# Root by ScalarE with a Newton step, and large node groups alternating with small ones, in a graph attention layer

## The chip, the cores and the metric

One core of one Trainium2 chip. The metric is the device time of one execution in microseconds (us). Engines: PE (TensorE), DVE (VectorE), ACT (ScalarE), POOL (GpSimd), SP (SyncE, DMA issue only).

## The reference, cut to what matters

N = 6250 nodes with 256 features, E = 106250 edges sorted by target node `dst`, 8 heads of 32.

```python
x1 = layernorm(x)                       # first residual base
xn = layernorm(x1) * g1 + b1
q, k, v = xn @ Wq + bq, xn @ Wk + bk, xn @ Wv + bv
ep = edge_attr @ We + be                # 64 -> 32, the same for all heads
score = sum_d(q[dst] * (k[src] + ep)) * scale * edge_weight
attn = softmax of score over the edges of one dst
out = segment_sum(attn * v[src], dst) @ Wo + bo
r0 = x1 + alpha * out
r1 = x + r0 + beta * (gelu((layernorm(r0) * g2 + b2_ln) @ W1 + b1_ff) @ W2 + b2_ff)
result = r1 + layernorm(r1) @ Wf.T + bf
```

Each layernorm divides by the square root of the variance plus 1e-5. Everything is float32.

## The kernel before

The node stage (to about 240 us) computes k, v and q of all nodes into tables in DRAM, and sorts the nodes by degree. The 6250 nodes are put into 49 groups of 128 with similar degree; `RANKED` (line 37) holds the slots per group, from 38 down to 9, that is the largest degree allowed in it. A slot is one edge for each of 128 nodes. `ORDER` (line 39) says in which order the groups are worked: the two smallest first, then from the largest down, so the last one has 11 slots. `CAP` are the slots in that order.

The window stage (from about 240 us) does the edge work. The slots of a group are cut into chunks of up to 6 (`chunk_sizes`, line 50); the 863 slots make 165 chunks. The parts, each a queue of its own engine in an order written out by hand:

- POOL loads the edges of a group (`edges`, L849), its nodes (`nodes`, L859), and then gathers k and v row by row of each slot with one indirect DMA per slot (`gather`, L870) into a ring of 54 slots. A gather into occupied ring places waits for PE's sums of the old ones (`agg_done`). `edges(v)` waits for the last use of one of 3 edge buffers, `nodes(v)` for one of 7 node buffers: `residual1` and the query copy of group v-7. Behind the first chunk of group w+2 stand `power(w)` (L877), which raises the variances of loop w to -0.5, and `scatter(w-5)` (L881), which writes the finished rows out.
- DVE runs loops w = 0 to 53. In loop w: four short operations of the softmax of group w (L1211 to L1229); `attention(w-1)` (L1256), which waits for PE's last sums of group w-1; `output(w-5)` (L1313); the first chunk of group w+1; `shifts(w)` (L1306); then the weighing (L1238) of group w's chunks, with `residual1(w-3)` (L1271), `residual0(w-1)` (L1264) and the statistics between them; `variances(w)` (L1299), the inverse (L1249), and the other chunks of group w+1. A chunk is three sweeps: key plus edge term (L1176), times query (L1188), sum per head (L1196).
- ACT in loop w: the query copy of w+1 (L1090), the exponent (L1083), copies of transposed edges (`efT_copy`, L1066), `norms(w)` (L1102) and their copy (L1109), Gelu of group w-2 in two parts (L1119), and `table_back` (L1124), one Exp on a single column, so that the table of Exp is loaded before it is needed. Behind it come the edge copies of the chunks from the fourth on.
- PE in loop w: transposes of edges (L923), `block_out(w-3)` (L997), which waits for `out_done`, i.e. `output` of the same DVE loop; attention's output projection, the sums of each chunk (L944, two matmuls per slot, which wait for the weighing), the turn of the norms (L971), `last_layer(w-4)` (L1005) and `hidden(w-2)` (L986) in two halves, the second behind the second chunk's sums; then, alternating, the edge term (`spread`, L934) of the later chunks of w+1 and the sums of the later chunks of w.

Loops 49 to 53 only drain the layers behind the attention. A last stage (`general_stage`) takes groups that overflow their slots; here it has nothing to do.

Of the kernel before, what the change touches and what calls it, by code (L numbers as in the profile page):

```python
# [12 lines left out]
P = 128  # L13
# [24 lines left out]
       17, 17, 17, 16, 16, 16, 16, 16, 15, 15, 15, 15, 14, 14, 14, 14, 13, 13, 13, 12, 12, 11, 11, 9)  # L38
ORDER = [NW - 1, NW - 2, *range(NW - 2)]
CAP = tuple(RANKED[r] for r in ORDER)  # L40
# [667 lines left out]
def window_stage(nc, t, keep):  # L708

    with ExitStack() as ctx:  # L710
        sb, ps, sem = declare(ctx, nc)
        ident = keep["ident"]
        EDB, NDB, EWB, RSB = 3, 7, 3, 3
        ring = sb("ring", [P, SLOTS, 2 * D])
# [22 lines left out]
        veps, rstd, shift = sb("o_veps", [P, 2]), sb("o_rstd", [P, 2]), sb("o_shift", [P, 2])  # L737
        half = sb("o_half", [P, 2])
        norm = sb("norm", [P, 2, D])
        normT = sb("normT", [P, 2, KC, P])  # L740
        hT = sb("hT", [P, FC, P])
        out = [sb(f"o_out{i}", [P, D]) for i in range(2)]

# [11 lines left out]
        we_in, w_in, we_zero, b1_ps, wprep = sem("we_in"), sem("m_w_in"), sem("we_zero"), sem("b1_ps"), sem("m_wprep")  # L755
        slot_made, slot_done, half_made, fill_done = sem("slot_made"), sem("slot_done"), sem("half_made"), sem("fill_done")
        turned, copied, ep_ps = sem("turned"), sem("copied"), sem("ep_ps")
# [4 lines left out]
        stat0_done, stat1_done, veps_done = sem("stat0_done"), sem("stat1_done"), sem("m_veps_done")  # L762
        rstd_done, shift_done, norm_done = sem("m_rstd_done"), sem("m_shift_done"), sem("norm_done")
        h_ps, gelu_done, wf_ps, out_done = sem("h_ps"), sem("gelu_done"), sem("wf_ps"), sem("out_done")
        out_dma = [sem(f"out_dma{i}") for i in range(2)]

# [74 lines left out]
        def _(pool):  # L841
# [32 lines left out]

            def power(w):
                pool.wait_ge(veps_done, w)
                nc.gpsimd.tensor_tensor(rstd[:], veps[:], half[:], ALU.pow).then_inc(rstd_done, 1)  # L877

            def scatter(y):
                pool.wait_ge(out_done, y + 1)  # L880
                pool.indirect_dma_start(t["out"][:, :],  # L881
                                        bass.IndirectOffsetOnAxis(ap=keep["nid"][:, y:y + 1].bitcast(U32), axis=0),
                                        out[y % 2][:], None).then_inc(out_dma[y % 2], 16)

# [4 lines left out]
            nc.gpsimd.iota(slot_i[:], [[1, MAXC]], base=0, channel_multiplier=0).then_inc(slot_made, 1)  # L889
            nc.gpsimd.memset(half[:], -0.5).then_inc(half_made, 1)  # L890
            pool.wait_ge(half_made, 1)
            known, powered = 2, 0
            for g in range(G):
                while known < NW and FIRST[known] - 3 <= g:
                    edges(known)
                    nodes(known)
                    known += 1
                gather(g)
                if FIRST[powered + 3] == g:
                    powered += 1  # L900
                    power(powered)
                    if inside(powered - LAG):
                        scatter(powered - LAG)
            for w in range(powered + 1, LAST):
                if inside(w - LAG):
                    scatter(w - LAG)
                if stats(w):
                    power(w)
            for i in range(2):
                pool.wait_ge(out_dma[i], 16 * len(range(i, NW, 2)))  # L910

# [147 lines left out]
        def _(act):  # L1059
# [62 lines left out]
            def table_back():  # L1122

                nc.scalar.activation(warm[:], keep["has"][:, 0:1], ACT.Exp)  # L1124

            act.wait_ge(slot_made, 1)
            nc.scalar.activation(slot[:], slot_i[:], ACT.Copy).then_inc(slot_done, 1)
# [12 lines left out]
            for w in range(LAST):  # L1140
# [18 lines left out]
                if inside(w - 2):  # L1159
                    gelu(w - 2, 0)  # L1160
                    gelu(w - 2, 1)
                    table_back()
                for g in todo[3:]:
# [3 lines left out]
        def _(dve):  # L1167
# [125 lines left out]
            def variances(w):  # L1293
                if w in use_norm:
                    dve.wait_ge(norm_done, NORMS[w + 1])
                dve.wait_ge(stat0_done, 2 * min(w, NW))
                if w >= 3:
                    dve.wait_ge(stat1_done, 2 * min(w - 2, NW))
                nc.vector.tensor_scalar(veps[:], mv[:, :, 1], EPS, None, ALU.add).then_inc(veps_done, 1)  # L1299

            def shifts(w):

                if w > 2:
                    dve.wait_ge(norm_done, NORMS[w])
                dve.wait_ge(rstd_done, shifts_before(w) + 1)
                nc.vector.scalar_tensor_tensor(out=shift[:], in0=mv[:, :, 0], scalar=-1.0, in1=rstd[:],  # L1306
                                               op0=ALU.mult, op1=ALU.mult).then_inc(shift_done, 1)

            def output(y):
                if y >= 2:  # L1310
                    dve.wait_ge(out_dma[y % 2], 16 * (y // 2))
                dve.wait_ge(wf_ps, y + 1)
                nc.vector.tensor_tensor(out[y % 2][:], p_v[:, 0:D], res1[y % RSB][:], ALU.add).then_inc(out_done, 1)  # L1313

# [383 lines left out]
```

## Time and profile before

| | |
|---|---|
| median of 3 runs | 1649.6 us (1649.39 to 1649.81) |
| the profiled execution | 1645.58 us, its span 1643.8 us |
| PE busy | 1355.9 us (82%) |
| DVE busy | 1364.8 us (83%) |
| POOL busy | 1130.5 us (69%) |
| ACT busy | 589.6 us (36%) |
| gathers (L870) | 863, 953 ns each, 259.8 us of issue time before them |
| granted TensorE clock | 0.943 of full speed over the span |

POOL's busy share leaves out the issue time between two indirect DMAs, in which it can do nothing else. Times of an operation overlap with the next one's by up to 0.1 us, so a sum of busy times is not quite an elapsed time. A loop of the window stage is told by its first softmax operation (L1211): loop 2 starts at 342.9 us, loop 10 at 608.9, loop 35 at 1284.6, loop 40 at 1400.0, loop 48 at 1572.4.

### The profile page before, as it was taken

To read this page: it belongs to the slowest core of one execution; us is meant where nothing else is said; L and a number is where in the kernel's file an instruction comes from. 1 tells how busy PE (TensorE), PEld (TensorE's weight loads), DVE (VectorE), ACT (ScalarE), POOL (GpSimd) and SP (SyncE) were. 2 spreads that over 40 slices of the span, in tenths; PEclk is the share of its full clock that TensorE was granted. 3 is DMA by queue.
4 is the path that set the end of the run, shared out by engine and by line. 5 is a ranking of instruction groups with operands and counts; after the bars stand their busy time and mean duration, and the time that the engine had idled before them with its cause. 6 is when DMAs were issued, how large, how long until landed. Compare 5 with 4: busy or idle time off the path is not lost. (4 is left out here: it accounts for less than half of the span.)

```text
span 1643.8 us, 21456 instructions
## 1 busy us (share of the span) xinstructions
PE 1355.9 (82%) x7371; PEld 1119.9 (68%) x7371; DVE 1364.8 (83%) x1799; ACT 589.6 (36%) x1353; POOL 1130.5 (69%) x1284
## 2 busy tenths in 40 slices
PE   4676873667988889888888888988988999999985
PEld 2343643556877767777777777877777787877874
DVE  4778642899999999989898989898898899888851
ACT  7732221121323323333333333333433434344442
POOL 3864347757777777777777777777777777777611
PEclk9988995778999999999999999999999999999997
DMA  5764349757777777777777777776776777676500
GB/s 179 239 226 149 145 179 310 229 162 222 220 230 217 215 221 219 216 219 215 218 218 222 211 218 212 218 223 205 218 219 205 215 219 213 208 208 205 163 7 14
DMA packets 110971, 330.78 MB, mean 201 GB/s; under 512 B 21934, under 2 KB 31151, under 8 KB 110735
## 3 DMA queue, kind: packets, MB, share of 16 engines
q0 software_dynamic: 83744, 286.48, 57.7%
q1 hardware_dynamic: 27118, 42.92, 7.3%
q8 instruction: 61, 1.00, 0.2%
q14 instruction: 48, 0.39, 0.1%
HBM read 290.79 MB, written 38.54 MB: 200 GB/s over the span
## 5 line engine op out<-in xcount | busy, mean ns | idle before, releaser
L870 POOL DMA_INDIRECT ring<-kv_table,edge x863 | 822.2, 953 | 272.8 <-issue 259.8
L944 PE MATMUL m_agg<-ring,ident 128*128 128x256 f32 x1726 | 417.7, 391 | 34.2 <-DVE ring L1238 33.9
L944 PEld LDWEIGHTS m_agg<-ring,ident 128*128 128x128 f32 x1726 | 324.3, 195 | 79.7 <-DVE ring L1238 39.6
L1176 DVE TENSOR_TENSOR ring<-ring,m_ep 128x1536 f32<-128x1536 f32 (+3 forms) x165 | 253.9, 1539 | 62.0 <-DMA ring<-kv_table,edge 58.2
L1188 DVE TENSOR_TENSOR ring<-ring,m_x 128x1536 f32<-128x1536 f32 (+3 forms) x165 | 255.5, 1549 | 15.1 <-ACT m_x L1083 4.9
L1196 DVE TENSOR_REDUCE score<-ring 128x48 f32<-128x1536 f32 (+3 forms) x165 | 255.4, 1548 | 8.9
L1238 DVE TENSOR_TENSOR ring<-ring,m_x 128x1536 f32<-128x1536 f32 (+3 forms) x158 | 240.9, 1535 | 3.6 <-ACT m_x L1083 3.6
L997 PE MATMUL m_v<-w,hT 128*128 128x256 f32 x784 | 188.5, 395 | 50.7 <-DVE o_out L1313 50.7
L934 PE MATMUL m_ep<-we,efT 99*128 99x96 f32 (+3 forms) x1184 | 169.1, 284 | 52.5 <-ACT efT L1066 38.2
L997 PEld LDWEIGHTS m_v<-w,hT 128*128 128x128 f32 x784 | 149.9, 196 | 79.7 <-DVE o_out L1313 60.0
L934 PEld LDWEIGHTS m_ep<-we,efT 99*128 99x128 f32 (+2 forms) x1184 | 154.8, 200 | 69.4 <-ACT efT L1066 52.5
L986 PEld LDWEIGHTS m_h<-normT,w 128*128 128x128 f32 x1568 | 186.1, 192 | 18.0 <-issue 15.6
L986 PE MATMUL m_h<-normT,w 128*128 128x128 f32 x1568 | 195.4, 278 | 0.0
L1119 ACT ACTIVATE hT<-m_h,b 128x128 f32<-128x128 f32 x392 | 111.7, 367 | 230.8 <-PE m_h L986 230.8
L923 PE MATMUL m_turn<-ident,edge 128*99 128x128 f32 (+2 forms) x592 | 98.9, 287 | 45.6 <-ACT normT L1109 31.5
L1066 ACT ACTIVATE efT<-m_turn 99x512 f32<-99x512 f32 (+2 forms) x165 | 90.3, 547 | 102.6 <-PE m_turn L923 102.6
L923 PEld LDWEIGHTS m_turn<-ident,edge 128*99 128x99 f32 (+2 forms) x592 | 76.5, 169 | 60.9 <-issue 25.7
L388 PE MATMUL n_pkv<-wn,xT 128*128 128x512 f32 x196 | 104.5, 659 | 14.1 <-DVE kv L476 13.8
L1109 ACT ACTIVATE normT<-m_turn 128x512 f32<-128x512 f32 (+1 forms) x51 | 29.6, 580 | 187.0 <-PE m_turn L971 187.0
L1094 ACT ACTIVATE attT<-m_turn 128x256 f32<-128x256 f32 x49 | 18.8, 383 | 196.7 <-PE m_turn L952 196.7
L476 DVE TENSOR_TENSOR kv<-n_pkv,bias 128x512 f32<-128x512 f32 x49 | 33.7, 688 | 48.1 <-PE n_pkv L388 43.9
L881 POOL DMA_INDIRECT out<-o_out,nid x49 | 51.1, 1044 | 31.4 <-DVE o_out L1313 23.6
(164 smaller groups left out, 1613.8 us busy)
## 6 DMA issues: line engine op xcount, KB each, us to landing
node_table<-nt SPq DMA_DIRECT2D x49, 384.0 KB, 3.0
ring<-kv_table,edge POOLq DMA_INDIRECT x863, 3.7
kv_table<-kv SPq DMA_DIRECT2D x49, 256.0 KB, 2.6
x<-in_x SPq DMA_DIRECT2D x7, 896.0 KB, 6.5
w<-in_W SPq DMA_DIRECT2D x2, 1024.0 KB
blk<-in_dst,blk_no POOLq DMA_INDIRECT x50, 4.0
edge<-in_edges,ptr_i POOLq DMA_INDIRECT x49, 5.0
nd<-node_table,nid POOLq DMA_INDIRECT x49, 5.1
```

The costliest lines, as they stand in the source:

```text
L388: last = pe.matmul(pkv[n % 2][:], xT[n % XTB][:, c], wn[:, c, 0:2 * D], start=c == 0, stop=c == KC - 1)
L870: pool.indirect_dma_start(ring[:, PLACE[g] + i, :], None, t["kv"][:, :], bass.IndirectOffsetOnAxis(ap=edge[v % EDB][:, s0 + i, ED + 1:ROW] ...
L923: m = pe.transpose(p_turn[0:n, j * P:(j + 1) * P], flat[:, j * TURN:j * TURN + n], ident[:])
L934: m = pe.matmul(p_ep[g % 2][:, third * DH:third * DH + cols], efT[g % 2][0:n, j], we3[0:n, j % 2, 0:cols], start=j % 2 == 0, stop=j % 2 == ...
L944: m = pe.matmul(p_agg[:, 0:D], ident[:], ring[:, PLACE[g] + i, D:2 * D], start=s0 + i == 0, stop=s0 + i == CAP[v] - 1)
L986: m = pe.matmul(p_h[part][:, i * P:(i + 1) * P], w1[:, c, f * P:(f + 1) * P], normT[:, 0, c], start=c == 0, stop=c == KC - 1)
L997: pe.matmul(p_v[:, 0:D], hT[:, f], w2[:, f], start=f == 0, stop=False)
L1119: m = nc.scalar.activation(hT[:, f], p_h[part][:, i * P:(i + 1) * P], ACT.Gelu, bias=b1[:, f:f + 1])
L1176: nc.vector.tensor_tensor(a, a, p_ep[g % 2][:, 0:k * DH].rearrange("p (k d) -> p k d", d=DH).unsqueeze(2).broadcast_to([P, k, H, DH]), ALU.add
L1188: nc.vector.tensor_tensor(a, a, p_q.unsqueeze(1).broadcast_to([P, k, D]), ALU.mult).then_inc(pr_done, 1)
L1196: nc.vector.tensor_reduce(score[v % 2][:, s0:s0 + k], heads(ring[:, PLACE[g]:PLACE[g] + k, 0:D]), AX.X, ALU.add).then_inc(red_done, 1)
L1238: nc.vector.tensor_tensor(a, a, exps(v)[:, s0:s0 + k].unsqueeze(3).broadcast_to([P, k, H, DH]), ALU.mult).then_inc(wv_done, 1)
```

## The change

- `ORDER`: still the two smallest groups first; then the eight largest, each followed by one of the eight smallest of the rest (slots 38, 11, 26, 12, 25, 12, 24, 13, 23, 13, 22, 13, 22, 14, 21, 14), then the others from 21 down to 14. The last group has 14 slots.
- `power` is gone from POOL. ACT gets `deviation(w)`, a Sqrt of the variances, behind the second Gelu part and ahead of `table_back`. DVE's `shifts(w)` becomes five operations instead of one: with s the root and y = 1/s it forms y(1.5 - 0.5 v y y), one Newton step, and then the shift. Each waits for the one before.
- `scatter(y)` stands one group later in POOL's queue, behind the first chunk of group y+8.
- 4 edge buffers for 3, 6 node buffers for 7, 3 output buffers for 2.

```diff
--- before.py
+++ after.py
@@ -36,7 +36,7 @@
 
 RANKED = (38, 26, 25, 24, 23, 22, 22, 21, 21, 21, 20, 20, 20, 19, 19, 19, 19, 19, 18, 18, 18, 18, 18, 17, 17,
        17, 17, 17, 16, 16, 16, 16, 16, 15, 15, 15, 15, 14, 14, 14, 14, 13, 13, 13, 12, 12, 11, 11, 9)
-ORDER = [NW - 1, NW - 2, *range(NW - 2)]
+ORDER = [NW - 1, NW - 2, *(r for i in range(8) for r in (i, NW - 3 - i)), *range(8, NW - 10)]
 CAP = tuple(RANKED[r] for r in ORDER)
 MAXC = max(CAP)
 GS = 27
@@ -710,7 +710,7 @@
     with ExitStack() as ctx:
         sb, ps, sem = declare(ctx, nc)
         ident = keep["ident"]
-        EDB, NDB, EWB, RSB = 3, 7, 3, 3
+        EDB, NDB, EWB, RSB, OB = 4, 6, 3, 3, 3
         ring = sb("ring", [P, SLOTS, 2 * D])
         edge = [sb(f"edge{i}", [P, max(CAP[i::EDB]), ROW]) for i in range(EDB)]
         nd = [sb(f"nd{i}", [P, 3, D]) for i in range(NDB)]
@@ -735,11 +735,11 @@
         res1 = [sb(f"res1_{i}", [P, D]) for i in range(RSB)]
         bn, mv = sb("o_bn", [P, 2, 6]), sb("o_mv", [P, 2, 2])
         veps, rstd, shift = sb("o_veps", [P, 2]), sb("o_rstd", [P, 2]), sb("o_shift", [P, 2])
-        half = sb("o_half", [P, 2])
+        sd, inv_sd, sq, vsq = sb("o_sd", [P, 2]), sb("o_inv_sd", [P, 2]), sb("o_sq", [P, 2]), sb("o_vsq", [P, 2])
         norm = sb("norm", [P, 2, D])
         normT = sb("normT", [P, 2, KC, P])
         hT = sb("hT", [P, FC, P])
-        out = [sb(f"o_out{i}", [P, D]) for i in range(2)]
+        out = [sb(f"o_out{i}", [P, D]) for i in range(OB)]
 
         p_turn = ps("m_turn", [P, 512])
         p_ep = [ps(f"m_ep{i}", [P, 512]) for i in range(2)]
@@ -753,16 +753,16 @@
...
-        out_dma = [sem(f"out_dma{i}") for i in range(2)]
+        out_dma = [sem(f"out_dma{i}") for i in range(OB)]
...
@@ -872,42 +872,31 @@
                                                 ap=edge[v % EDB][:, s0 + i, ED + 1:ROW].bitcast(U32), axis=0)
                                             ).then_inc(kv_in[g % INFLIGHT], 16)
 
-            def power(w):
-                pool.wait_ge(veps_done, w)
-                nc.gpsimd.tensor_tensor(rstd[:], veps[:], half[:], ALU.pow).then_inc(rstd_done, 1)
-
             def scatter(y):
                 pool.wait_ge(out_done, y + 1)
                 pool.indirect_dma_start(t["out"][:, :],
                                         bass.IndirectOffsetOnAxis(ap=keep["nid"][:, y:y + 1].bitcast(U32), axis=0),
-                                        out[y % 2][:], None).then_inc(out_dma[y % 2], 16)
+                                        out[y % OB][:], None).then_inc(out_dma[y % OB], 16)
 
             edges(0)
             nodes(0)
             edges(1)
             nodes(1)
             nc.gpsimd.iota(slot_i[:], [[1, MAXC]], base=0, channel_multiplier=0).then_inc(slot_made, 1)
-            nc.gpsimd.memset(half[:], -0.5).then_inc(half_made, 1)
-            pool.wait_ge(half_made, 1)
-            known, powered = 2, 0
+            known, stored = 2, 0
             for g in range(G):
                 while known < NW and FIRST[known] - 3 <= g:
                     edges(known)
                     nodes(known)
                     known += 1
                 gather(g)
-                if FIRST[powered + 3] == g:
-                    powered += 1
-                    power(powered)
-                    if inside(powered - LAG):
-                        scatter(powered - LAG)
-            for w in range(powered + 1, LAST):
-                if inside(w - LAG):
-                    scatter(w - LAG)
-                if stats(w):
-                    power(w)
-            for i in range(2):
-                pool.wait_ge(out_dma[i], 16 * len(range(i, NW, 2)))
+                if FIRST[stored + LAG + 3] == g:
+                    scatter(stored)
+                    stored += 1
+            for y in range(stored, NW):
+                scatter(y)
+            for i in range(OB):
+                pool.wait_ge(out_dma[i], 16 * len(range(i, NW, OB)))
 
         @block.tensor
         def _(pe):
@@ -1123,6 +1112,11 @@
 
                 nc.scalar.activation(warm[:], keep["has"][:, 0:1], ACT.Exp)
 
+            def deviation(w):
+
+                act.wait_ge(veps_done, w)
+                nc.scalar.activation(sd[:], veps[:], ACT.Sqrt).then_inc(sd_done, 1)
+
             act.wait_ge(slot_made, 1)
             nc.scalar.activation(slot[:], slot_i[:], ACT.Copy).then_inc(slot_done, 1)
             query(0)
@@ -1159,6 +1153,8 @@
                 if inside(w - 2):
                     gelu(w - 2, 0)
                     gelu(w - 2, 1)
+                if stats(w):
+                    deviation(w)
                     table_back()
                 for g in todo[3:]:
                     efT_copy(g)
@@ -1291,8 +1287,6 @@
                 nc.vector.bn_aggr(mv[:, 1], bn[:, 1]).then_inc(stat1_done, 1)
 
             def variances(w):
-                if w in use_norm:
-                    dve.wait_ge(norm_done, NORMS[w + 1])
                 dve.wait_ge(stat0_done, 2 * min(w, NW))
                 if w >= 3:
                     dve.wait_ge(stat1_done, 2 * min(w - 2, NW))
@@ -1300,17 +1294,28 @@
 
             def shifts(w):
 
+                n = shifts_before(w)
+                dve.wait_ge(sd_done, w - 1)
+                nc.vector.reciprocal(inv_sd[:], sd[:]).then_inc(rstd_done, 1)
+                dve.wait_ge(rstd_done, 4 * n + 1)
+                nc.vector.tensor_tensor(sq[:], inv_sd[:], inv_sd[:], ALU.mult).then_inc(rstd_done, 1)
+                dve.wait_ge(rstd_done, 4 * n + 2)
+                nc.vector.scalar_tensor_tensor(out=vsq[:], in0=sq[:], scalar=-0.5, in1=veps[:],
+                                               op0=ALU.mult, op1=ALU.mult).then_inc(rstd_done, 1)
+                dve.wait_ge(rstd_done, 4 * n + 3)
                 if w > 2:
                     dve.wait_ge(norm_done, NORMS[w])
-                dve.wait_ge(rstd_done, shifts_before(w) + 1)
+                nc.vector.scalar_tensor_tensor(out=rstd[:], in0=vsq[:], scalar=1.5, in1=inv_sd[:],
+                                               op0=ALU.add, op1=ALU.mult).then_inc(rstd_done, 1)
+                dve.wait_ge(rstd_done, 4 * n + 4)
                 nc.vector.scalar_tensor_tensor(out=shift[:], in0=mv[:, :, 0], scalar=-1.0, in1=rstd[:],
                                                op0=ALU.mult, op1=ALU.mult).then_inc(shift_done, 1)
 
             def output(y):
-                if y >= 2:
-                    dve.wait_ge(out_dma[y % 2], 16 * (y // 2))
+                if y >= OB:
+                    dve.wait_ge(out_dma[y % OB], 16 * (y // OB))
                 dve.wait_ge(wf_ps, y + 1)
-                nc.vector.tensor_tensor(out[y % 2][:], p_v[:, 0:D], res1[y % RSB][:], ALU.add).then_inc(out_done, 1)
+                nc.vector.tensor_tensor(out[y % OB][:], p_v[:, 0:D], res1[y % RSB][:], ALU.add).then_inc(out_done, 1)
 
             nc.vector.memset(we3[:], 0.0).then_inc(we_zero, 1)
             nc.vector.memset(ones[:], 1.0).then_inc(fill_done, 1)
```

## Rows read from the trace of the kernel before

**Rows 1.** Timeline of POOL, three places: start us, us, engine, line.

```profile
244.44 1.02 POOL L849 DMA_INDIRECT edge<-in_edges,ptr_i  x1 [8.87 <-POOLq L120]
...
899.55 0.95 POOL L870 DMA_INDIRECT ring<-kv_table,edge  x1 [0.30 <-issue]
...
901.44 1.04 POOL L881 DMA_INDIRECT out<-o_out,nid  x1 [0.20 <-issue]
902.79 0.98 POOL L870 DMA_INDIRECT ring<-kv_table,edge  x1 [0.30 <-issue]
...
1555.51 1.01 POOL L881 DMA_INDIRECT out<-o_out,nid  x1 [0.30 <-issue]
```

**Rows 2.** Stretches: length, busy us of PE, PEld, DVE, ACT, POOL, clock, DMA.

```profile
342.90:608.90 266.00, 222.30 (x1271) 193.05 (x1271) 250.68 (x261) 81.82 (x185) 196.40 (x205) 0.95 0.71 213
608.90:1284.60 675.70, 592.71 (x3441) 510.77 (x3442) 619.65 (x737) 242.81 (x553) 518.47 (x549) 0.98 0.72 217
...
1400.00:1572.40 172.40, 158.12 (x934) 136.15 (x934) 150.73 (x213) 71.10 (x168) 118.01 (x126) 1.00 0.62 184
```

**Rows 3.** Waits of DVE in stretches from 342.9, 608.9 (two) and 1284.6.

```profile
DVE ring L1176 <- DMA ring<-kv_table,edge: 4.7, 6, 1.5
...
DVE ring L1176 <- DMA ring<-kv_table,edge: 34.0, 26, 4.0
DVE att L1256 <- PE m_agg L944: 4.1, 7, 1.4
...
DVE att L1256 <- PE m_agg L944: 22.6, 13, 2.8
```

**Rows 4.** Groups by line, DVE and ACT: busy us, mean ns, idle before.

```profile
L1176 DVE TENSOR_TENSOR ring<-ring,m_ep 128x1536 f32<-128x1536 f32 (+3 forms) x165 | 253.9, 1539 | 62.0 <-DMA ring<-kv_table,edge 58.2
...
L1249 DVE RECIPROCAL inv<-den 128x8 f32<-128x8 f32 x48 | 9.8, 204 | 0.7
...
L1124 ACT ACT_TABLE_LOAD x49 | 62.9, 1283 | 0.9
```

**Rows 5.** Timeline of DVE in a loop of 14 slots, to the next attention.

```profile
1422.54 0.28 DVE L1211 TENSOR_TENSOR score<-score,ews 128x112 f32<-128x112 f32 x1
1422.85 0.27 DVE L1217 SCALAR_TENSOR_TENSOR score<-pen,score 128x112 f32<-128x112 f32 x1
...
1425.51 0.48 DVE L1256 SCALAR_TENSOR_TENSOR att<-m_agg,has,inv 128x256 f32<-128x256 f32 x1 [1.69 <-PE m_agg L944]
...
1428.11 1.75 DVE L1188 TENSOR_TENSOR ring<-ring,m_x 128x1536 f32<-128x1536 f32 x1
...
1431.64 0.15 DVE L1306 SCALAR_TENSOR_TENSOR o_shift<-o_mv,o_rstd 128x2 f32<-128x2 f32 x1
1431.71 1.75 DVE L1238 TENSOR_TENSOR ring<-ring,m_x 128x1536 f32<-128x1536 f32 x1
...
1447.99 0.48 DVE L1256 SCALAR_TENSOR_TENSOR att<-m_agg,has,inv 128x256 f32<-128x256 f32 x1 [1.68 <-PE m_agg L944]
```

**Rows 6.** Timeline of PE in the same loop.

```profile
1433.51 2.86 PE L944 MATMUL m_agg<-ring,ident 128*128 128x256 f32 x12
...
1437.58 0.65 PE L923 MATMUL m_turn<-ident,edge 128*99 128x128 f32 x4 [0.78 <-ACT normT L1109]
```

**Rows 7.** Timeline of ACT: exponent (group of 14), copy (group of 19).

```profile
1426.07 0.25 ACT L1083 ACTIVATE m_x<-score 128x112 f32<-128x112 f32 x1
...
839.15 0.60 ACT L1066 ACTIVATE efT<-m_turn 99x512 f32<-99x512 f32 x1
```

**Rows 8.** Timeline at the end: DVE in loop 48, ACT in loop 50.

```profile
1579.19 1.75 DVE L1238 TENSOR_TENSOR ring<-ring,m_x 128x1536 f32<-128x1536 f32 x1 [3.62 <-ACT m_x L1083]
...
1607.05 1.28 ACT L1124 ACT_TABLE_LOAD   x1
1608.35 0.20 ACT L1124 ACTIVATE warm<-has 128x1 f32<-128x1 f32 x1
1608.45 1.08 ACT L1102 ACTIVATE norm<-res,o_shift,o_rstd 128x256 f32<-128x256 f32 x2
```

More of the change, by code:

```diff
@@ L755, in window_stage @@
         we_in, w_in, we_zero, b1_ps, wprep = sem("we_in"), sem("m_w_in"), sem("we_zero"), sem("b1_ps"), sem("m_wprep")
-        slot_made, slot_done, half_made, fill_done = sem("slot_made"), sem("slot_done"), sem("half_made"), sem("fill_done")
+        slot_made, slot_done, fill_done = sem("slot_made"), sem("slot_done"), sem("fill_done")
         turned, copied, ep_ps = sem("turned"), sem("copied"), sem("ep_ps")
@@ L762, in window_stage @@
         stat0_done, stat1_done, veps_done = sem("stat0_done"), sem("stat1_done"), sem("m_veps_done")
-        rstd_done, shift_done, norm_done = sem("m_rstd_done"), sem("m_shift_done"), sem("norm_done")
+        sd_done, rstd_done, shift_done, norm_done = sem("sd_done"), sem("m_rstd_done"), sem("m_shift_done"), sem("norm_done")
         h_ps, gelu_done, wf_ps, out_done = sem("h_ps"), sem("gelu_done"), sem("wf_ps"), sem("out_done")
-        out_dma = [sem(f"out_dma{i}") for i in range(2)]
+        out_dma = [sem(f"out_dma{i}") for i in range(OB)]
         WPREP = KC + 3
```

## Prediction

> **What bounds the kernel now.** I first read the stretches view of the window stage, then the waits of DVE, then one loop in order of time. A loop w of this stage works on group w (weighing and summing its `mine` slots m) and already scores group w+1 (its `todo` slots t). Before the change POOL sets the pace: a gather costs 0.95 us plus 0.30 of issue, 1.25 us, and POOL goes from one to the next with hardly a stall from 244.44 to the last scatter beside gathers at 1555.51 [rows 1]. DVE is close behind. In the 25 loops with groups of 21 to 16 slots (608.9 to 1284.6, 675.7 us, 27.0 per loop) DVE waits only 34.0 us for landed gathers and 4.1 us for PE's sums [rows 2, 3]; from 1284.6 on, with groups of 15 to 11 slots, it waits no longer for gathers but 22.6 us for PE's sums [rows 3]. So three engines lie within a few per cent of each other, and relief of POOL can return what DVE waits for gathers, no more: 4.7 + 34.0 = 38.7 us.
>
> **What a DVE loop costs.** In the 25 loops the slots sum to 452 (m) and 446 (t). DVE sweeps each scored slot three times and each weighed slot once, 1.75 us for six slots in every sweep that stands here (0.292 a slot) [rows 5]; with the shorter chunks in it, a sweep has a mean of 1.539 us for 863/165 = 5.23 slots, so a scored slot costs 3 x 1.539/5.23 = 0.883 us [rows 4]. The working time is 675.7 - 34.0 - 4.1 and some 2 us of smaller waits = 635.6 us; the slots take 446 x 0.883 + 452 x 0.292 = 525.8; the rest is 4.4 us per loop. D = 4.4 + 0.292m + 0.883t. Test on the first 8 loops (m 201, t 184): 256.4 us, and the trace has 266.0, with 4.7 of it waits for gathers and about 5 smaller ones [rows 2, 3].
>
> **What a PE loop costs.** DVE's attention of group w-1 waits for PE's last sums of w-1, and PE's block output waits for the output that DVE writes just behind it. The engines are locked once per loop. In a loop of 14 and 14 slots DVE's attention starts at 1425.51, PE's first sums at 1433.51 (right behind the first weigh of 1431.71), the next attention at 1447.99: 8.0 + 14.5 = 22.5 us, where D is only 20.9 [rows 5, 6]. Twelve summing matmuls are 2.86 us, two per slot, 0.48 us per slot [rows 6]. So C = 22.5 + 0.48(m - 14); if the next group has only two chunks, a turn (0.65) and a spread of about 0.8, together 1.4 us, leave the chain [rows 6]. A loop lasts as long as the larger of D and C, plus waits for gathers.
>
> **The change, part by part.**
> (a) POOL's power goes. From the gather at 899.55 to the one at 902.79 are 3.24 us; gather 1.25 and scatter 1.35 (901.44 to 902.79) leave 0.64 us for the power [rows 1]. Some 46 of them lie before the last gather: 30 us of POOL. POOL also no longer stops for the variances. I take all 34.0 us of gather waits in the 25 loops as gone: POOL then needs 22 x 1.25 + 0.1 = 27.6 us for a group of 19 and DVE 26.7 + 0.8 = 27.5. The four power waits of the drained end are hidden by PE there.
> (b) DVE gets a reciprocal and three [128x2] operations, each waiting for the one ahead, right between the first chunk and the first weigh. Nearest rows: 204 ns for a reciprocal [rows 4], 0.15 us for the shift [rows 5]. Sum 0.20 + 3 x 0.15 = 0.65, plus a semaphore gap each: 1422.54 + 0.28 to 1422.85 is 0.03 [rows 5], so 0.8 us. Bounds: 0.07 each if they overlapped as the shift and the weigh behind it do (1431.64, 1431.71 [rows 5]), 0.3 in all; 1.1 with gaps of 0.1. I take 0.8, since each does depend on its predecessor. It is on DVE's path, and also on PE's, since the first sums wait for the first weigh. So D and C both grow by 0.8: in the 25 loops 20.0 us, in the 5 behind them (to 1400.0) 4.0.
> (c) ACT gets the root, and with Gelu on one side and Exp on the other each window already pays two table loads, of 1283 ns each [rows 4]. I bound the load of the root between 0 (if it shared a table) and one more of 1.28 us, and take 1.28 + 0.2 = 1.5 us, as two different functions do load twice now. Queued behind it on ACT are the query copy, the exponent, and for groups of four or more chunks a copy that PE's last spread and sums wait for. In the 14-slot loop the exponent starts at 1426.07 and ends near 1426.3, the product that needs it at 1428.11: 1.8 us of slack, so hidden [rows 5, 7]. In loops of 19 and 20 slots the copy follows straight on the warm-up (839.15); PE then has some 0.7 us to spare, so up to 0.8 us in each of 8 loops; I take 2 us in all (0 to 6) [rows 7].
> A page of the Trainium skill speaks against this edit: "ScalarE: Activation LUTs", section "What ACT_TABLE_LOAD costs", has each switch at 1283 ns plus a drain of about 1380. The trace agrees with the load, but shows no such drain: the warm-up at 1608.35 starts 0.02 us after the load of 1607.05 ends [rows 8].
> (d) The order. Loops 10 to 39 (608.9 to 1400.0) of before recur with the same groups as 18 to 47. Before, loops 2 to 9 took 266.0 us and 40 to 47 took 172.4, together 438.4 [rows 2]. They are replaced by 16 alternating ones. The light ones (m,t) = (11,26), (12,25), (12,24), (13,23), (13,22) twice, (14,21) twice are bound by D + 0.8: 31.4 + 30.8 + 29.9 + 29.3 + 56.8 + 55.6 = 233.8. The heavy ones, m = 38, 26, 25, 24, 23, 22, 22, 21 with t = 11 to 14, have a D + 0.8 of only 190.4 in sum, but C + 0.8 of 33.4 + 27.7 + 27.2 + 28.1 + 27.6 + 27.1 + 27.1 + 26.7 = 224.9. Total 458.7, so **+20.3**. The reason: DVE's heavy work (scoring) comes one loop ahead of PE's heavy work (summing), and with alternating sizes the maxima of both are paid in turn.
> (e) Buffers. The fourth edge buffer and third output buffer cost nothing on an engine; the edge load's wait is relaxed. With 6 node buffers the node load of v waits for the first residual of loop v-3; POOL then still has the rest of two loops (some 45 us) before group v is scored. I take 0.
> (f) The end. The last group has 14 slots, not 11: 3 x (0.29 + 0.48) = 2.3. The exponent of the last loop comes late already (DVE idle 3.62 before 1579.19) [rows 8]: +1.5. In the drained loops the norm starts right on the warm-up (1608.45): +1.5 and, with half a us of slack, +1.0; the last shift +0.8 [rows 8]. Sum 7.
>
> **Sum.** 25 loops: -34.0 + 20.0 = -14.0; five: +4.0; the paired ones +20.3; ACT +2; the end +7: **+19.3**. The profiled execution is 1645.6 us (span 1643.8), so 1664.9; against the median of 1649.6, **1669** us.
>
> **Rivals.**
> 1. The pairs do smooth the load: PE catches up in the light loops and DVE never waits for it in heavy ones. Then they cost D, 34.5 us less: 1634 us. For it: PE is idle at times in every loop. Against: the lock per loop, seen at 14 slots. Point of decision: DVE's wait for PE's sums in heavy loops, about 4 us or none. 0.17.
> 2. The Newton chain is nearly free (0.3 us a loop): 0.5 x 47 = 24 less, 1645 us. For it the overlap of independent small operations, against it the dependence. 0.12.
> 3. The node buffer becomes the bound: POOL, held at the node load, keeps DVE waiting for gathers as now. None of the 34.0 us comes back: 1703 us; half of them, 1686. It decides when the node load's wait for the residual lasts longer than POOL's lead. For it: without the power POOL runs up to this wait. 0.11.
> 4. POOL stays the bound in pace even so, since 1.25 us per gather is unchanged: a group of 19 takes 27.6, of 21 30.1 us. These are DVE's new times within 0.3 us; it gives the forecast again and is no case apart.
> 5. A switch holds ACT for twice the time of its load [rows 4], 1.28 us more around the root: the product in loops of 14 and 15 slots then waits 1 us (5 loops), the copy in 8 loops 1.3, the end three times 1.3. That is 19 us more, 1688 us. Against it: the warm-up that starts right behind its load [rows 8]. 0.03. This is what the Trainium skill, "ScalarE: Activation LUTs", "What ACT_TABLE_LOAD costs", would lead to.
>
> **How the numbers follow.** The forecast has 0.57. Its own range is 1655 to 1683 (Newton 0.65 to 1.1 us, heavy loops within 1 us each). The range for 8 in 10 goes to most of rival 2 and half of rivals 1 and 3: 1640 to 1687. Anything within 0.2% (3.3 us) of the median is what a measurement of this kernel cannot tell from no change. Faster by more than that: rival 1 and a part of 2, 0.20. Same: 0.08, from rival 2 and a half-true rival 1. Slower: 0.72.
>
> **What would show it.** The wait of DVE for gathers falls from 38.7 us to under 10; its wait for PE's sums rises, with some 4 us in each of the first heavy loops; four small operations stand ahead of the first weigh, 0.8 us in all; a third table load of 1283 ns per window; a POOL that stalls on PE's sums or the residual rather than never. I would be wrong most of all if PE's chain in a heavy loop were shorter than 27 us, or if DVE still waited for gathers.

## The result and the profile after

The changed kernel takes **1663.8 us** (median of 5 runs, 1659.4 to 1666.2), against 1649.6 before (median of 5 runs, 1648.3 to 1650.8): a ratio of **1.0081, 95% interval 1.0066 to 1.0097**, so slower by 0.8%. The forecast was 1669. The profiled execution took 1662.85 us, its span 1661.1 against 1643.8: +17.3 us, where the sum said +19.3; the medians are 14.2 us apart. Executions of the changed kernel spread over 7 us, so a stretch is known to a few us at best. Lines 1172, 1184, 1234 and 1252 are what 1176, 1188, 1238 and 1256 were.

The stretches view of the changed kernel: the 16 alternating loops, the 25 loops of 21 to 16 slots, the five behind them, and the end. The columns are those of [rows 2].

```profile
337.60:799.70 462.10, 401.43 (x2209) 345.90 (x2210) 410.59 (x537) 178.58 (x390) 319.18 (x337) 0.91 0.69 205
799.70:1461.40 661.70, 592.16 (x3466) 511.90 (x3466) 633.48 (x838) 277.13 (x603) 488.63 (x515) 0.99 0.73 217
1461.40:1579.40 118.00, 105.55 (x624) 91.33 (x624) 107.96 (x161) 53.21 (x117) 73.13 (x77) 1.00 0.61 178
1579.40:1661.10 81.70, 53.73 (x262) 42.22 (x260) 19.32 (x68) 34.19 (x67) 5.92 (x7) 0.82 0.03 10
```

Before, the same work stood at 438.4 (266.00 + 172.40), 675.70, 115.4 and 71.4 us [rows 2]. DVE's busy time in the 25 loops rises by 13.8 us while the stretch gets 14.0 shorter: waits have been exchanged for work. The waits of DVE, first in the alternating loops, then in the 25:

```profile
DVE att L1252 <- PE m_agg L933: 34.5, 8, 6.9
DVE res L1260 <- PE m_h L950: 3.6, 5, 1.2
...
DVE att L1252 <- PE m_agg L933: 8.3, 10, 2.3
```

No wait for a gather is left in either (4.7 and 34.0 before [rows 3]); the wait for PE's sums has one entry per heavy group, eight in all. POOL stood before only for a few waits, 11.2 us for PE's sums (10.4 of them at once, at 355.9) and 2.9 for the variances, until its last gather. Now it stands 16.7 us for the sums, and for the first residual:

```profile
POOL nd L859 <- DVE res L1267: 54.0, 19, 10.4
```

A heavy loop (26 slots weighed, 12 scored) on DVE, from one attention to the next: 26.8 us, where [rows 5] had 22.5 for 14 slots. The new operations step by 0.19 to 0.24 us each, except that the weigh starts 0.08 behind the shift, since it does not depend on it.

```profile
403.14 0.48 DVE L1252 SCALAR_TENSOR_TENSOR att<-m_agg,has,inv 128x256 f32<-128x256 f32 x1
...
408.94 0.15 DVE L1299 RECIPROCAL o_inv_sd<-o_sd 128x2 f32<-128x2 f32 x1
409.13 0.16 DVE L1301 TENSOR_TENSOR o_sq<-o_inv_sd 128x2 f32<-128x2 f32 x1
409.32 0.20 DVE L1303 SCALAR_TENSOR_TENSOR o_vsq<-o_sq,o_veps 128x2 f32<-128x2 f32 x1
409.56 0.16 DVE L1308 SCALAR_TENSOR_TENSOR o_rstd<-o_vsq,o_inv_sd 128x2 f32<-128x2 f32 x1
409.76 0.16 DVE L1311 SCALAR_TENSOR_TENSOR o_shift<-o_mv,o_rstd 128x2 f32<-128x2 f32 x1
409.84 1.75 DVE L1234 TENSOR_TENSOR ring<-ring,m_x 128x1536 f32<-128x1536 f32 x1
...
429.93 0.48 DVE L1252 SCALAR_TENSOR_TENSOR att<-m_agg,has,inv 128x256 f32<-128x256 f32 x1 [4.18 <-PE m_agg L933]
```

PE in the same loop works without a gap from 419.20 on; its last 14 slots are what DVE's attention waits for, after it had finished scoring the 12 slots of the next group:

```profile
419.20 2.76 PE L933 MATMUL m_agg<-ring,ident 128*128 128x256 f32 x12
421.79 1.95 PE L975 MATMUL m_h<-normT,w 128*128 128x128 f32 x16
423.58 6.21 PE L933 MATMUL m_agg<-ring,ident 128*128 128x256 f32 x28
```

ACT's groups by line have three kinds of table load, for the root (L1118), the warm-up (L1113, L1124 in [rows 4]) and Gelu (L1108):

```profile
L1118 ACT ACT_TABLE_LOAD x51 | 65.4, 1283 | 0.9
L1113 ACT ACT_TABLE_LOAD x51 | 65.4, 1283 | 0.9
L1108 ACT ACT_TABLE_LOAD x49 | 62.9, 1283 | 0.9
```

### The profile page after: what moved, and what is told of

Its sections match the earlier page's. It is cut to its first block and busy times, and to the rows that moved or that the text cites. A ratio compares the mean times of both kernels' runs of the same rounds, so it can differ in the third digit from the quotient of the medians.

```text
span 1661.1 us, 21711 instructions
## 1 busy us (share of the span) xinstructions
PE 1378.8 (83%) x7371; PEld 1138.1 (69%) x7371; DVE 1395.1 (84%) x2003; ACT 667.4 (40%) x1459; POOL 1081.6 (65%) x1232
## 5 line engine op out<-in xcount | busy, mean ns | idle before, releaser
L933 PE MATMUL m_agg<-ring,ident 128*128 128x256 f32 x1726 | 412.2, 389 | 27.6 <-DVE ring L1234 27.6
L986 PE MATMUL m_v<-w,hT 128*128 128x256 f32 x784 | 200.4, 413 | 40.8 <-DVE o_out L1318 40.8
L923 PE MATMUL m_ep<-we,efT 99*128 99x96 f32 (+2 forms) x1184 | 174.8, 291 | 63.4 <-ACT efT L1055 53.1
L923 PEld LDWEIGHTS m_ep<-we,efT 99*128 99x128 f32 (+1 forms) x1184 | 160.2, 205 | 79.3 <-ACT efT L1055 65.1
L986 PEld LDWEIGHTS m_v<-w,hT 128*128 128x128 f32 x784 | 158.3, 207 | 75.5 <-DVE o_out L1318 52.5
L1108 ACT ACTIVATE hT<-m_h,b 128x128 f32<-128x128 f32 x392 | 111.7, 368 | 234.9 <-PE m_h L975 234.9
L912 PE MATMUL m_turn<-ident,edge 128*99 128x128 f32 (+2 forms) x592 | 104.8, 299 | 44.6 <-ACT normT L1098 30.9
L912 PEld LDWEIGHTS m_turn<-ident,edge 128*99 128x99 f32 (+2 forms) x592 | 80.4, 178 | 59.6 <-issue 24.6
L388 PE MATMUL n_pkv<-wn,xT 128*128 128x512 f32 x196 | 105.2, 663 | 13.8 <-DVE kv L476 13.6
L859 POOL DMA_INDIRECT nd<-node_table,nid x49 | 46.3, 946 | 63.2 <-DVE res L1267 54.0
```

The lines of the kernel that those rows point to most:

```text
L388: last = pe.matmul(pkv[n % 2][:], xT[n % XTB][:, c], wn[:, c, 0:2 * D], start=c == 0, stop=c == KC - 1)
L912: m = pe.transpose(p_turn[0:n, j * P:(j + 1) * P], flat[:, j * TURN:j * TURN + n], ident[:])
L923: m = pe.matmul(p_ep[g % 2][:, third * DH:third * DH + cols], efT[g % 2][0:n, j], we3[0:n, j % 2, 0:cols], start=j % 2 == 0, stop=j % 2 == ...
L933: m = pe.matmul(p_agg[:, 0:D], ident[:], ring[:, PLACE[g] + i, D:2 * D], start=s0 + i == 0, stop=s0 + i == CAP[v] - 1)
L986: pe.matmul(p_v[:, 0:D], hT[:, f], w2[:, f], start=f == 0, stop=False)
L1108: m = nc.scalar.activation(hT[:, f], p_h[part][:, i * P:(i + 1) * P], ACT.Gelu, bias=b1[:, f:f + 1])
```

## The experiments

The theory to be tested: the alternating order costs, the Newton step costs, POOL's relief gives back about as much as the latter, and the end is a loss of its own. Each time stands against the kernel before as timed beside it. "Order" below is the list of groups alone. The old order has no room for a fourth edge buffer (each of its buffers needs more slots, and 832 bytes of a partition were left for an output buffer of 1024), so runs in the old order have 3 edge, 7 node and 3 output buffers; the run with seven node buffers shows what that choice is worth.

**The order alone**, in the kernel before.

```diff
-ORDER = [NW - 1, NW - 2, *range(NW - 2)]
+ORDER = [NW - 1, NW - 2, *(r for i in range(8) for r in (i, NW - 3 - i)), *range(8, NW - 10)]
```

> The kernel before with the new order of the groups alone (POOL's power, 3 edge, 7 node and 2 output buffers stay). Theory (one lock per loop between DVE and PE, so that the larger of scoring-heavy DVE loops and summing-heavy PE loops is paid): the sixteen alternating loops cost about 446 to 455 us where their counterparts in the old order cost 438.4, DVE waits some 4 us for PE's sums behind each of the eight heavy groups, and the longer last group adds 2; together 10 to 20 us slower than before. Rival (alternating sizes smooth the load, and the slowdown of the changed kernel comes from the root alone): within 3 us of before, or faster.

Measured: 1655.4 against 1646.3 us, ratio 1.0051 (1.0034 to 1.0067). The 16 alternating loops and DVE's waits in them:

```profile
340.80:799.50 458.70, 396.67 (x2216) 342.30 (x2216) 400.32 (x474) 154.55 (x358) 332.59 (x348) 0.92 0.68 202
...
DVE att L1256 <- PE m_agg L944: 35.8, 8, 6.5
DVE res L1264 <- PE m_h L961: 7.5, 6, 1.5
DVE ring L1176 <- DMA ring<-kv_table,edge: 4.4, 2, 2.3
```

The order costs 458.7 - 438.4 = 20.3 us in these loops by itself, with no Newton step in it, more than the 446 to 455 us expected. The 30 loops behind them give 6.8 us back (784.3 against 791.1), for DVE waits there 27.2 us for gathers instead of 34.0; presumably POOL gets ahead in the alternating loops. So the whole kernel loses only 8 to 9 us, less than the 10 to 20 expected. The end (1583.8 to 1655.0) takes 71.2 us against 71.4, though its last group has 14 slots instead of 11: the three slots cost nothing.

**The root alone**, in the old order.

```diff
-ORDER = [NW - 1, NW - 2, *(r for i in range(8) for r in (i, NW - 3 - i)), *range(8, NW - 10)]
+ORDER = [NW - 1, NW - 2, *range(NW - 2)]
-        EDB, NDB, EWB, RSB, OB = 4, 6, 3, 3, 3
+        EDB, NDB, EWB, RSB, OB = 3, 7, 3, 3, 3
```

> Root on ACT, Newton step on DVE, old order of the groups, 3 edge, 7 node and 3 output buffers (a fourth edge buffer has no room in the old order, where it must hold 38, 26, 25 and 24 slots at once). Theory (the order cost what the order alone showed, 9 us or 0.5%; the Newton chain costs DVE 0.8 us a loop and takes back what DVE waited for gathers): DVE's gather waits fall from 38.7 to under 8 us, DVE's own work grows by 38, the drained end is some 8 us longer: 1648 to 1658 us where before is 1650, ratio 1.000 to 1.006. Rival (the root is the whole of the slowdown, the order's cost is hidden once POOL is relieved): ratio 1.007 to 1.010.

Measured: 1650.7 against 1650.7 us, ratio 0.9997 (0.9983 to 1.001). Its first eight loops take 266.4 us. The stretches behind them, in the bounds of [rows 2] except that the second holds both late ones:

```profile
604.30:1267.90 663.60, 592.23 (x3460) 511.83 (x3459) 633.37 (x837) 277.00 (x602) 502.06 (x529) 0.98 0.74 222
1267.90:1566.30 298.40, 264.30 (x1544) 227.03 (x1544) 263.82 (x405) 137.50 (x302) 185.15 (x195) 0.99 0.61 179
1566.30:1649.10 82.80, 56.36 (x288) 45.12 (x286) 18.31 (x67) 35.17 (x71) 5.92 (x7) 0.82 0.03 10
```

The 25 loops gain 12.1 us, the late ones lose 10.6 (298.4 against 287.8) and the end 11.4. What POOL gives back in the middle is paid away behind it, and the root by itself comes out at nothing. (The stretches of this one execution add up to +5.3 us of span, with the start of loop 2 5.0 us earlier; the ratio of all runs says zero.) What is left of the changed kernel's loss, 1.0081 over 0.9997, comes with the order.

**Without the Newton step**: the reciprocal of the root is used as it is, so this kernel leaves the refinement out and is less exact.

```diff
-                nc.vector.tensor_tensor(sq[:], inv_sd[:], inv_sd[:], ALU.mult).then_inc(rstd_done, 1)
-                nc.vector.scalar_tensor_tensor(out=vsq[:], in0=sq[:], scalar=-0.5, in1=veps[:],
...
-                nc.vector.scalar_tensor_tensor(out=rstd[:], in0=vsq[:], scalar=1.5, in1=inv_sd[:],
...
+                nc.vector.reciprocal(rstd[:], sd[:]).then_inc(rstd_done, 1)
+                dve.wait_ge(rstd_done, n + 1)
```

> The changed kernel in its new order, with the Newton step left out: DVE takes the reciprocal of ACT's root and uses it as it is, so three small DVE operations per loop are gone (the result is less exact). Theory (the chain of dependent small operations is on the path of DVE and of PE): 3 x 0.19 us in 47 loops, 22 to 29 us faster than the changed kernel, that is 8 to 15 us faster than before. Where POOL's pace sets in again (groups of 19 need 27.6 us there) up to a third of it is lost. Rival (the small operations hide behind others, 0.07 us each): 0 to 10 us faster than the changed kernel.

Measured: 1636.8 against 1646.3 us, ratio 0.9936 (0.9913 to 0.9959).

```profile
338.20:793.40 455.20, 398.35 (x2212) 344.43 (x2212) 402.76 (x489) 178.20 (x390) 320.25 (x336) 0.92 0.71 208
793.40:1557.90 764.50, 694.56 (x4085) 601.78 (x4084) 727.36 (x907) 328.10 (x718) 562.10 (x592) 0.99 0.73 216
1557.90:1633.70 75.80, 50.57 (x262) 39.58 (x260) 16.89 (x53) 34.08 (x67) 5.92 (x7) 0.86 0.03 11
```

Three operations of 0.16 to 0.20 us busy cost 6.9 us in the alternating loops (462.1) and 15.2 in the 30 others (779.7). The 5.9 us at the end (81.7) are mostly something else. The last output and the last operation of all, in the changed kernel, then here:

```profile
1643.52 0.42 DVE L1318 TENSOR_TENSOR o_out<-m_v,res 128x256 f32<-128x256 f32 x1 [5.18 <-PE m_v L995]
...
1656.57 0.27 DVE L1565 MEMSET g_num<- 128x256 f32 x1
```

```profile
1618.55 0.42 DVE L1310 TENSOR_TENSOR o_out<-m_v,res 128x256 f32<-128x256 f32 x1 [5.46 <-PE m_v L995]
...
1631.61 0.27 DVE L1557 MEMSET g_num<- 128x256 f32 x1
```

From the start of loop 48 to the last output it takes 64.1 us there and 60.6 here. 3.2 of this is a lower clock of PE in that one profile, as the kernel with seven node buffers below, with the step in it, needs 60.9: the step costs 0.3 us. The other 2.4 us lie behind the last operation (4.3 against 1.8 us to the end of the span), where none of this work is done. By the ratios, 1.0081 against 0.9936, the step costs 24 us in all. **The same in the old order** (3 edge, 7 node buffers) asks whether the order and the step add up:

> Old order, 3 edge, 7 node, 3 output buffers, root on ACT, reciprocal on DVE used as it is, no Newton step (less exact). Against the run of the root alone in the old order it has three small DVE operations fewer per loop. Theory: 3 x 0.19 us in 47 loops are worth at most 27 us, but POOL's pace (27.6 us for a group of 19, against 26.9 of DVE) now sets in again in the old order, where POOL never gets ahead: 15 to 25 us faster than with the Newton step, 10 to 20 us faster than before. Rival (the small operations overlap in the old order): less than 8 us.

Measured: 1630.8 against 1650.7 us, ratio 0.9877 (0.9855 to 0.9899). The step costs 1.2% in the old order (0.9997 against 0.9877) and 1.45% in the new (1.0081 against 0.9936); the order costs 0.6% without the step and 0.8% with it. They add up within the intervals.

**Three edge and seven node buffers** in the changed kernel (the second line of the diff above, alone).

> The changed kernel in its new order with 3 edge and 7 node buffers again. Theory (POOL's 54 us of waits for the node buffer lie in the slack of its lead): those waits go to the ring or to the edge buffer instead, the time stays within 3 us of the changed kernel. Rival (the sixth-buffer wait delays gathers that DVE needs): the gather waits of DVE that are left (20.9 us in the profile of the changed kernel, most of them before the first loop) shrink and the kernel is 5 us or more faster.

Measured: 1661.6 against 1650.7 us, ratio 1.007 (1.0049 to 1.009), not to be told from the changed kernel's 1.0081; the alternating loops take 462.1 us in both. Against the root alone it differs by the order only, and that is 0.7%. POOL's waits between 300 and 1560 us:

```profile
POOL edge L849 <- DVE ring L1172: 30.3, 17, 5.0
POOL ring L870 <- PE m_agg L933: 29.0, 14, 12.7
```

The 54.0 us at the node buffer are gone and others stand in their place. POOL has that time to spare.

**The end on POOL again**: the changed kernel, with the power back on POOL from loop 48 on, where there are no gathers left to disturb, and no root or warm-up on ACT and neither reciprocal nor Newton step on DVE there.

```diff
+                if y + LAG >= TAIL and stats(y + LAG):
+                    power(y + LAG)
...
-                if stats(w):
+                if stats(w) and w < TAIL:
                     deviation(w)
...
+                if w - 1 >= TAIL:
+                    dve.wait_ge(pow_done, w - TAIL)
```

> The changed kernel, but from loop 48 on the inverse root is POOL's power again, as before the change, and ACT makes no root and no warm-up there; all else, order and Newton step of the other loops too, as changed. Theory (in the drained loops the root waits on ACT behind Gelu and holds up DVE's shift and residual, and PE with them): from the start of loop 48 to the end it takes 72 to 75 us instead of 81.7, so the kernel is 6 to 10 us faster than the changed one, ratio to before 1.002 to 1.005. Rival (the longer end comes from the 14 slots of the last group): 0 to 3 us faster.

Measured: 1655.0 against 1649.7 us, ratio 1.0043 (1.0026 to 1.0059), clear of the changed kernel's interval. In order of time, ACT in the changed kernel, where the norm of a drained loop stands behind Gelu, root and warm-up, two loads among them:

```profile
1615.42 1.28 ACT L1118 ACT_TABLE_LOAD   x1
1616.72 0.20 ACT L1118 ACTIVATE o_sd<-o_veps 128x2 f32<-128x2 f32 x1
1616.94 1.28 ACT L1113 ACT_TABLE_LOAD   x1
1618.34 1.08 ACT L1091 ACTIVATE norm<-res,o_shift,o_rstd 128x256 f32<-128x256 f32 x2
```

PE in the changed kernel, then in this one:

```profile
1617.52 0.59 PE L987 MATMUL m_v<-res,ident 128*128 128x256 f32 x2
1619.47 0.66 PE L960 MATMUL m_turn<-ident,norm 128*128 128x128 f32 x4 [1.36 <-ACT norm L1091]
...
1623.22 6.31 PE L975 MATMUL m_h<-normT,w 128*128 128x128 f32 x32
```

```profile
1618.43 0.59 PE L999 MATMUL m_v<-res,ident 128*128 128x256 f32 x2
1618.86 0.60 PE L972 MATMUL m_turn<-ident,norm 128*128 128x128 f32 x4
...
1621.84 3.84 PE L987 MATMUL m_h<-normT,w 128*128 128x128 f32 x32
...
1580.30:1651.20 70.90, 48.39 (x262) 38.93 (x260) 16.44 (x52) 19.75 (x49) 9.02 (x11) 0.89 0.03 12
```

With the power on POOL, PE turns the norm without a gap; with the root on ACT it idles 1.36 us. The end is 70.9 us, what it was before. By the ratios about half of the measured loss lay there, some 6 us.

The 32 hidden matmuls take 3.84 us with the power on POOL and 6.31 in the changed kernel, but the gap alone does not decide this. The kernel with seven node buffers has the same queues and the same gap at this place, and here PE is as fast:

```profile
1621.60 0.66 PE L960 MATMUL m_turn<-ident,norm 128*128 128x128 f32 x4 [1.36 <-ACT norm L1091]
...
1624.62 3.84 PE L975 MATMUL m_h<-normT,w 128*128 128x128 f32 x32
```

**The root and the inverse on ACT in one**, as exp(-0.5 ln v), in the old order: no warm-up, and DVE has only its shift.

```diff
-                nc.scalar.activation(sd[:], veps[:], ACT.Sqrt).then_inc(sd_done, 1)
+                nc.scalar.activation(sd[:], veps[:], ACT.Ln).then_inc(ln_done, 1)
+                act.wait_ge(ln_done, w)
+                nc.scalar.activation(rstd[:], sd[:], ACT.Exp, scale=-0.5).then_inc(sd_done, 1)
...
-                    table_back()
```

> Old order, 3 edge, 7 node, 3 output buffers; ACT makes the whole inverse root as exp(-0.5 ln v), two operations on 2 columns behind Gelu, and the warm-up Exp behind it is left out; DVE has the single shift operation of before, POOL no power. Theory (POOL's relief is worth what DVE waits for gathers, if nothing is added to DVE): gather waits of 38.7 us mostly vanish, 20 to 35 us faster than before. If logarithm and exponent lie in different table sets, a third load of 1283 ns shows per loop and the end is some 3 us longer. Rival (POOL's gathers still set the pace, the power was only 0.64 us of 27): no more than 10 us faster.

Measured: 1627.5 against 1650.7 us, ratio **0.9857** (0.9832 to 0.9883). The stretch of the 25 loops:

```profile
606.70:1259.60 652.90, 587.58 (x3462) 509.12 (x3461) 617.90 (x738) 276.47 (x603) 494.70 (x520) 0.99 0.75 223
```

DVE is back at 617.9 us of busy time (619.65 before [rows 2]), and the gather waits have fallen from 34.0 to 8.8 us, with 10.1 for PE's sums. This is the relief of POOL without its price on DVE; the end, with two loads in ACT's queue there too, still takes 81.1 us. ACT pays as many loads as with the root, one for the Ln and one for the Exp, beside Gelu's:

```profile
L1120 ACT ACT_TABLE_LOAD x51 | 65.4, 1283 | 0.9
L1122 ACT ACT_TABLE_LOAD x51 | 65.4, 1283 | 0.9
```

The Trainium skill, "ScalarE: Activation LUTs", section "Table sets: the hidden batching unit", has ln followed by exp as one load, since one set holds both. The trace does not agree for this compiled kernel: a load of 1283 ns stands before the Ln and another before the Exp, 51 times each.

**Both together**: the same, with POOL's power from loop 48 on.

> The log-exp kernel in the old order (ratio 0.986) with POOL's power from loop 48 on. Theory: its end, 81.1 us from the start of loop 48 in the profile, becomes 71 to 73; 8 to 10 us faster than without, 29 to 35 us faster than before, ratio 0.979 to 0.982. Rival: the end is bound by PE's own chain, under 3 us faster.

Measured: 1622.8 against 1649.7 us, ratio **0.9844** (0.9818 to 0.9869), the best of all; its end takes 73.6 us instead of 81.1. Its ratio can't be told from the former's 0.9857, as the intervals overlap, and it misses the 0.979 to 0.982 expected: of the 7.5 us that the end is shorter in the traces, the ratios show 2.

**The edge copy ahead of the Ln**: in groups of four and more chunks, the first copy that stood behind the Exp is put ahead of the Ln.

```diff
+                for g in todo[3:4]:
+                    efT_copy(g)
                 if stats(w) and w < TAIL:
                     deviation(w)
-                for g in todo[3:]:
+                for g in todo[4:]:
```

> As the run with log-exp and POOL's power at the end, and ACT copies the transposed edges of the fourth chunk ahead of the logarithm instead of behind both operations. Theory (in the loops of 19 and 20 slots PE's last spread and sums wait for this copy, which the two extra operations with their table load delay): DVE's waits for PE's sums in loops 13 to 19, 8.4 us with the copy behind, fall under 3; 4 to 8 us faster than without. Rival (those waits have another cause, or the exponent now comes late instead): no change or slower.

Measured: 1627.3 against 1649.7 us, ratio 0.9856 (0.9831 to 0.9882): nothing gained, where 4 to 8 us were expected. DVE's waits in the 25 loops, here and, below it, in the kernel of the run above:

```profile
DVE ring L1189 <- DMA ring<-kv_table,edge: 17.2, 16, 3.6
DVE att L1269 <- PE m_agg L945: 2.1, 6, 0.5
```

```profile
DVE att L1267 <- PE m_agg L945: 10.2, 11, 2.5
DVE ring L1187 <- DMA ring<-kv_table,edge: 7.9, 10, 1.5
```

Most of the wait for PE's sums was the queue on ACT, as it falls to 2.1 us; the waits for gathers grow by 9.3 us, so POOL's pace takes it back.

## Why the prediction was right, and where its parts were not

| step | forecast | the trace |
|---|---|---|
| 25 loops of 21 to 16 slots, with ACT's coupling | -14.0, +2 | -14.0 |
| five loops behind them | +4.0 | +2.6 |
| 16 alternating loops | +20.3 | +23.7 |
| the end | +7 | +10.3 |
| start of loop 2 | 0 | -5.3 |
| span | +19.3 | +17.3 |

**(a) POOL's power, -34.0: shown.** No gather wait is left in the 25 loops. The run of the root alone has none either, so it isn't the order or the edge buffer.

**(b) The Newton step, 0.8 us a loop: the size was right, its place in the sum not everywhere.** DVE's stretch without its three named waits is 424.0 us in the alternating loops (462.1 - 34.5 - 3.6) and 411.0 with the order alone (458.7 - 35.8 - 7.5 - 4.4): 13.0 us in 16 loops, 0.81 each, with the reciprocal. But the stretch grew by only 3.4, because the waits for gathers (4.4) and for the hidden layer (7.5, now 3.6) and 1.3 us of those for sums gave way. In the 25 loops it was 0.68 each (17.1 us, with all waits, the small ones too, taken off both stretches), and in the last eight of the old order 1.0 in length (180.7 against 172.4), 0.8 without DVE's waits: there the exponent comes 2.3 us later in sum (4.7 us of waits for it against 2.4).

**(c) The root on ACT.** Three loads per loop, as said, and the exponent hidden in the loops of the changed kernel; in the old order it wasn't quite, see (b). The copy queued behind the warm-up was put at +2 us; the wait for PE's sums in the 25 loops rose by 4.2 (8.3 against 4.1), within the 0 to 6 given. With the order alone it is 7.0 already, so the root's share of the rise may be only 1.3. The last run showed, in a kernel with as long a queue on ACT, that such a wait is mostly the copy's; in the changed kernel this was not tried. Rival 5, a switch of twice the load's time, fell: the root starts at 1616.72, 0.02 us behind a load that began at 1615.42 and took 1.28.

**(d) The order, +20.3: the terms held, their attribution did not.** DVE's loops without the three named waits were forecast at 424.2 us (190.4 and 233.8) and took 424.0. The lock, C minus D over the eight heavy loops, is 34.5 us, and the trace has 34.5, 6.9 of it in the group of 38 (forecast 7.4). The 3.4 us that the stretch came out longer are the wait for the hidden layer (3.6), for which the formula has no term. Where it misses more is in telling order from step. Without its 0.8 us a loop the same formula gives the order 445.9 us, that is +7.5, and the order alone measured +20.3: 11.9 of the 12.8 us between are waits for gathers (4.4) and the hidden layer (7.5). In the changed kernel POOL's relief takes away the first (0.3 are left without the Newton step), and the step half of the second (7.4 without it, 3.6 with it). That the sum came so near in the changed kernel is in this part luck. With the root on ACT in both, the order costs 15.0 us (462.1 against 266.4 + 180.7). Rival 1, that the pairs smooth the load, is refuted by the row of 34.5.

**(e) The buffers, 0: shown** for edge and node buffers by the run with seven of the latter; the third output buffer and the later scatter were not tried by themselves. Rival 3 was half true, for POOL does stand 54.0 us at the node load, but never for longer than 10.4, which its lead covers.

**(f) The end, +7: undersized, and for partly wrong reasons.** Three slots at 2.3 us cost nothing (71.2 with the order alone), and the +1.5 for the late exponent did not come, for DVE's wait of 3.62 [rows 8] is 0.7 in the changed kernel. What does cost is the root on ACT. From the start of loop 48 to the last output it takes 56.0 us before, 55.8 with the power on POOL, 60.9 with the root on ACT at PE's full clock (seven node buffers), and 64.1 in the profile of the changed kernel. So the queue on ACT costs some 5 us where the terms for it said 3.3 (1.5 + 1.0 + 0.8), and the last of these, the Newton chain, is all but hidden behind the warm-up (0.3). The step had no term for the other two: 3.2 us of PE at a lower clock in this profile, and 2.4 us behind the last operation.

The start of loop 2 lies between 337.6 and 343.1 us in the kernels profiled here, in no clear relation to what was changed, with one profile of each; the -5.3 us is taken to be of that kind, and without it the forecast's +19.3 would stand against +22.6.

## What to carry to other kernels

When several engines lie within a few per cent, relief of one returns at most what the others wait for it, here 38.7 us; the replacement must cost the next engine less than that, and three tiny dependent operations on it per loop cost 24 us. Interleaving large and small items smooths nothing where one engine works an item one step ahead of another and the two lock once per step: add the larger of the two chains loop by loop before reordering. Where a pipeline drains, move a serial step back to the engine that has become idle.

## What the hardware showed that was not expected

- **TensorE's clock at the end.** In the changed kernel PE idled 1.36 and 0.69 us before the norm's and the last layer's matmuls, and the hidden matmuls behind them were granted 0.58 of full speed, mostly the lower of the levels of 1.2 and 2.4 GHz. With seven node buffers PE idled the same 1.36 and 0.69 us, and the clock stayed at 1.00. First the changed kernel, then that one, in the stretches view:

```profile
1623.20:1629.50 6.30, 6.30 (x34) 6.28 (x34) 0.42 (x1) 1.14 (x4) 0.97 (x1) 0.58 0.06 21
```

```profile
1624.60:1628.50 3.90, 3.90 (x34) 3.87 (x34) 0.42 (x1) 1.14 (x5) 0.97 (x1) 1.00 0.10 34
```

Of the six profiled kernels with root or logarithm on ACT at the end all have the first gap (1.35 to 1.70 us); in four of them these matmuls took 5.91 to 6.42 us, in two 3.84. The five with the power on POOL have no gap there and all take 3.84. So the gap was there each time that the clock fell, but the clock did not fall each time; what decides it stays open.

- **The clock in alternating loops** is 0.91 against 0.99 in the equal ones behind them: the light loops leave PE idle for up to 3.7 us at a time while the next heavy group is scored. Whether it is this that lowers the clock was not isolated.
- **Time behind the work** isn't constant. Outside the span lie 1.8 us in the kernel before (1645.58 and 1643.8), 1.7 to 1.8 in every execution of the changed one, and 3.0 to 3.4 in every one of that with its end on POOL. Inside the span, 4.3 us follow the last operation in the changed kernel and 1.8 in the kernel before, the one without the Newton step and the one with its end on POOL. Why was not tried. It is one reason, beside the clock, that the span of the last is 9.9 us shorter than the changed kernel's while the ratios show only about 6.
